# Where ScalarE and VectorE split sums and normalise chunks in an attention and quantised-FFN kernel: three schedules moved

## What was changed

No arithmetic is added or taken out; only places in the order change, and two buffers of the weight sums swap names.

- The weight sums' splits move: the first two from key units 14 and 15 to 12 and 14, the other six from value columns (0,1) to (4,0) to columns (1,0) to (6,1).
- The weight sums' second read buffer is `xin[1]` instead of `xin[0]`, and its first sum buffer `xin[0]` instead of `xin[1]`, so the second read waits for the last chunk's low part, not for that of the one before. The first query chunk (its buffer shares `xin[0]`) is loaded after the seventh store, not after the eighth.
- In the second sequence the splits of the input sums of the first half begin after key unit 8 instead of 4, and the last two go under value columns (0,1) and (0,3).
- In the second sequence chunk 9 is normalised after unit 11, chunk 10 after unit 14, and chunk 11 under value product 0; chunks 12 to 15 each move one product later.

```diff
--- before.py
+++ after.py
@@ -107,9 +107,9 @@
         yy = a2("yy", [128, E], F32)
     ident_f = tf[:, 0, 0:128]
 
-    hw = [t.rearrange("p (o a c) -> p o a c", o=4, a=2) for t in (ln, xin[0].bitcast(BF16))]
+    hw = [t.rearrange("p (o a c) -> p o a c", o=4, a=2) for t in (ln, xin[1].bitcast(BF16))]
     hs = [t.rearrange("p (o c) -> p o c", o=4)
-          for t in (xin[1], tf.rearrange("p q c -> p (q c)")[:, 0:1024])]
+          for t in (xin[0], tf.rearrange("p q c -> p (q c)")[:, 0:1024])]
     tmp = [tmps[:, 0], tmps[:, 1]]
     ln_odd = tmps.rearrange("p a c -> p (a c)").bitcast(BF16)
     ltA = ko.rearrange("p c o a t -> p (c o a t)")[:, 0:8192].rearrange(
@@ -305,21 +305,21 @@
 
-    STAT_AT = [{0: 6, 1: 7, 9: 8, 12: 9}, {7: 8, 9: 9, 11: 10, 13: 11}]
-    HIGH_AT = [{0: 6, 2: 7, 10: 8, 13: 9}, {8: 8, 10: 9, 12: 10, 14: 11}]
+    STAT_AT = [{0: 6, 1: 7, 9: 8, 12: 9}, {7: 8, 10: 9, 13: 10}]
+    HIGH_AT = [{0: 6, 2: 7, 10: 8, 13: 9}, {8: 8, 11: 9, 14: 10}]
 
     SPILL_AT = {7: [0, 1], 8: [2, 3], 10: [4, 5], 11: [6, 7]}
 
-    CHUNK_UNDER = [{k: 10 + k for k in range(6)}, {k: 12 + k for k in range(4)}]
+    CHUNK_UNDER = [{k: 10 + k for k in range(6)}, {k: 11 + k for k in range(5)}]
 
     SUMS_AT = [[{8: [0, 1, 2], 9: [3], 10: [4], 11: [5, 6], 12: [7], 13: [8, 9], 14: [10], 15: [11]},
-                {4: [0, 1], 5: [2], 6: [3, 4], 7: [5], 8: [6, 7], 9: [8], 10: [9, 10], 11: [11],
-                 12: [12, 13], 13: [14], 14: [15]}],
+                {8: [0, 1, 2], 9: [3, 4], 10: [5], 11: [6, 7], 12: [8], 13: [9, 10], 14: [11],
+                 15: [12, 13]}],
                [{0: [0], 1: [1, 2], 2: [3], 3: [4, 5], 4: [6], 5: [7, 8], 6: [9], 7: [10],
                  8: [11, 12], 9: [13], 10: [14, 15]}, {}]]
-    SUMS_UNDER = {(0, 0): 12, (0, 1): 13, (0, 3): 14, (1, 0): 15}
+    SUMS_UNDER = [{(0, 0): 12, (0, 1): 13, (0, 3): 14, (1, 0): 15}, {(0, 1): 14, (0, 3): 15}]
 
@@ -329,8 +329,8 @@
 
-    HW_KG = {14: 0, 15: 1}
-    HW_V = {(0, 1): 2, (1, 0): 3, (1, 3): 4, (2, 2): 5, (3, 1): 6, (4, 0): 7}
+    HW_KG = {12: 0, 14: 1}
+    HW_V = {(1, 0): 2, (1, 3): 3, (3, 1): 4, (3, 3): 5, (5, 1): 6, (6, 1): 7}
 
     def sums_at(s, G, w):
         return SUMS_AT[G][min(s, 1)].get(w, [])
@@ -659,7 +659,7 @@
             if n == 0:
                 wait_lt(SY, 0, NCH - 1)
             elif n == 1:
-                wait_lo(SY, 0, NCH - 2)
+                wait_lo(SY, 0, NCH - 1)
             else:
                 SY.wait_ge(hw_out, 16 * (n - 1))
             for i in range(2):
@@ -697,9 +697,11 @@
                        hw[n % 2].rearrange("p o a c -> p o (a c)"), hw_out)
                     if n + 2 < N_HW:
                         weight_load(n + 2)
+                    if n == N_HW - 2:
+                        load_q(s, 0)
                 SY.wait_ge(hw_out, 16 * N_HW)
-
-            load_q(s, 0)
+            else:
+                load_q(s, 0)
             load_q(s, 1)
             wait_full(SY, "V", s, 1, 6, 3)
             for j in range(EC):
@@ -1295,8 +1297,8 @@
                             weight_hi(HW_V[k, c])
                         if g == 0 and by_products(s, 1) and (k, c) in SUMS_V:
                             sum_hi(s, 1, SUMS_V[k, c])
-                        if s == 0 and g == 0 and (k, c) in SUMS_UNDER:
-                            sum_hi(s, 0, SUMS_UNDER[k, c])
+                        if g == 0 and (k, c) in SUMS_UNDER[min(s, 1)]:
+                            sum_hi(s, 0, SUMS_UNDER[min(s, 1)][k, c])
                         if g == 0 and k in CHUNK_UNDER[min(s, 1)] and c == 1:
                             norm(s, CHUNK_UNDER[min(s, 1)][k])
             nxt = s + 1 < NSEQ
@@ -1628,8 +1630,8 @@
                             weight_lo(HW_V[k, c])
                         if g == 0 and by_products(s, 1) and (k, c) in SUMS_V:
                             sum_lo(s, 1, SUMS_V[k, c])
-                        if s == 0 and g == 0 and (k, c) in SUMS_UNDER:
-                            sum_lo(s, 0, SUMS_UNDER[k, c])
+                        if g == 0 and (k, c) in SUMS_UNDER[min(s, 1)]:
+                            sum_lo(s, 0, SUMS_UNDER[min(s, 1)][k, c])
                         if g == 0 and k in CHUNK_UNDER[min(s, 1)] and c == 2:
                             norm_c(s, CHUNK_UNDER[min(s, 1)][k])
             nxt = s + 1 < NSEQ
```

## The program it belongs to

```python
x = x + _layernorm(attn(_layernorm(x), WQ, WK, WV))          # 16 x 2048 x 1024, float32
x = x + _layernorm(ffn(_layernorm(x), w_int8, weight_scale, bias))

def attn(x, WQ, WK, WV):
    q = jnp.einsum('bse,ke->bsk', x, WQ)
    k = jnp.einsum('bse,ke->bsk', x, WK)
    v = jnp.einsum('bse,ve->bsv', x, WV)
    scores = jnp.einsum('bsk,btk->bst', q, k) * KEY_DIM ** (-0.5)
    masked = jnp.where(jnp.tril(scores) == 0, -jnp.inf, scores)
    return jnp.einsum('bst,btv->bsv', softmax(masked), v)

def ffn(x, w_int8, weight_scale, bias):      # rms norm, quantise per row to 8 bits, dense
    x_q = activation_quant(simple_rms_norm(x))
    return jnp.einsum('bsd,od->bso', x_q, w_int8 * weight_scale) + bias
```

## Baseline

| | |
|---|---|
| measured, median of 3 | 1590.31 us (1589.79 to 1597.38) |
| profiled execution, its own time | 1597.84 us |
| span of the slowest core (core 6) | 1596.5 us |
| spans of the 8 cores | 1582.3 to 1596.5 us |
| TensorE matmul busy | 1521.5 us, 95% |
| VectorE busy | 856.2 us, 54% |
| ScalarE busy | 451.4 us, 28% |
| GpSimd busy | 414.0 us, 26% |
| mean granted TensorE clock, core 6 | 0.987 |

### One profiled run, no edit

How to read it: one execution, slowest core, us unless ns; L and a number is a source line. 1 busy time by engine, 2 the same in 40 slices (tenths; PEclk the granted TensorE clock), 3 DMA queues, 4 the chain that set the end, 5 groups by cost and what they waited for, 6 DMA issues and landing times.

```text
span 1596.5 us, 21896 instructions; the slowest of 8 cores (1582.3 to 1596.5 us)
## 1 busy us (share of the span) xinstructions
PE 1521.5 (95%) x7195; PEld 707.2 (44%) x7312; DVE 856.2 (54%) x1622; ACT 451.4 (28%) x834; POOL 414.0 (26%) x349
## 2 busy tenths in 40 slices
PE   7999999997999999999999889999999999999994
PEld 3444444443444444445444334444444444444442
DVE  5646645412334657566785556622225566657566
ACT  4543453222211112122433355322221221112121
POOL 0315813745210111011321865400020101101021
PEclk9999999999999999999999999999999999999997
DMA  8988897135442343435797399332152533434441
GB/s 247 237 235 257 243 233 195 53 114 173 162 124 54 91 117 74 116 85 134 188 241 179 107 242 259 118 106 88 71 171 53 119 77 88 110 88 98 86 104 53
DMA packets 241888, 223.22 MB, mean 140 GB/s; under 512 B 177008, under 2 KB 189296, under 8 KB 241776
## 3 DMA queue, kind: packets, MB, share of 16 engines
q1 hardware_dynamic: 210784, 141.58, 35.5%
q10 hardware_dynamic: 21920, 47.19, 9.5%
q0 software_dynamic: 9072, 33.03, 6.8%
HBM read 129.50 MB, written 49.28 MB: 112 GB/s over the span
## 4 chain that ended last, share of the span: by engine, by line
PE 61%; DVE 11%; DMA 10%; issue 6%; POOL 5%; ACT 5%; SPq 1%; DVEq 0%; ACTq 0%; POOLq 0%
PE ps L997 7%; PE ps L996 7%; PE ps L998 6%; PE ps L1031 6%; PE ps L1018 5%; PE ps L1019 5%; PE ps L1017 5%; PE ps L949 4%; PE ps L947 3%; PE ps L951 3%; DMA qt<-qn 3%; PE ps L925 2%; PE ps L926 2%; PE ps L927 2%; PE ps L977 2%
## 5 line engine op out<-in xcount | busy, mean ns | idle before, releaser
L872 POOL TENSOR_TENSOR yy<-xc,yy 128x1024 f32<-128x1024 f32 x31 | 72.9, 2352 | 656.1 <-ACT yy L1239 656.1
L997 PE MATMUL ps<-kg,qb 128*128 128x512 bf16 (+3 forms) x640 | 219.2, 347 | 0.7
L996 PE MATMUL ps<-kg,qb 128*128 128x512 bf16 (+3 forms) x626 | 213.9, 346 | 0.8
L998 PE MATMUL ps<-kg,qb 128*128 128x512 bf16 (+3 forms) x626 | 213.6, 346 | 0.0
L1018 PE MATMUL ps<-v,pt 128*128 128x512 bf16 x540 | 204.7, 379 | 1.7 <-issue 0.5
L1019 PE MATMUL ps<-v,pt 128*128 128x512 bf16 x530 | 200.9, 379 | 0.2
L1017 PE MATMUL ps<-v,pt 128*128 128x512 bf16 x520 | 197.1, 379 | 0.6
L1031 PE MATMUL ps<-wfb,qt 128*128 128x512 bf16 x500 | 119.3, 390 | 25.0 <-DMA qt<-qn 23.2
L1097 ACT ACTIVATE stc<-stc,c 128x1 f32<-128x1 f32 x96 | 28.2, 294 | 392.4 <-DVE stc L1508 207.7
L1215 ACT ACTIVATE row<-row,stc 128x1024 f32<-128x1024 f32 (+7 forms) x48 | 43.1, 898 | 244.8 <-DVE stc L1486 244.8
L947 PE MATMUL ps<-ring,v 128*128 128x512 bf16 x248 | 95.6, 385 | 13.6 <-ACT v L1189 7.9
(11 more groups left out here) (219 smaller groups left out, 2809.8 us busy)
## 6 DMA issues: line engine op xcount, KB each, us to landing
ring<-wv_s ACTq DMA_DIRECT2D x56, 512.0 KB, 5.5
qb<-q_s SPq DMA_DIRECT2D x32, 512.0 KB, 4.3
xc<-x POOLq DMA_DIRECT2D x31, 512.0 KB, 4.6
out<-yy POOLq DMA_DIRECT2D x31, 512.0 KB, 5.4
ring<-h_s ACTq DMA_DIRECT2D x26, 512.0 KB, 4.0
xin<-x SPq DMA_DIRECT2D x24, 512.0 KB, 5.2
wv_s<-vso SPq DMA_DIRECT2D x4, 1792.0 KB, 10.4
q_s<-ko SPq DMA_DIRECT2D x12, 512.0 KB, 5.4
```

The lines of the kernel that those rows point to most:

```text
L872: GP.tensor_tensor(yy, xc[i % 2], yy, ALU.add).then_inc(g_o, 1)
L996: T.matmul(ps[:, 0:w], qh, kh, start=(j == 0), stop=False)
L997: T.matmul(ps[:, 0:w], qh, kl, start=False, stop=False)
L998: t = T.matmul(ps[:, 0:w], ql, kh, start=False, stop=(j == EC - 1 and k + 1 < len(ws)))
```

## Expected

The prediction took TensorE to bound the kernel where the change acts; 5 to 13 us plus 11 to 15 us, less some 2 us, made about 22 us, or 1568 us, range 1559 to 1582.

## Timing with the edit

Change in run time: -1.4%.

The changed kernel takes 1570.03 us (median of 4, 1569.18 to 1571.38); the kernel before, on the same chip, 1592.32 us. The ratio is 0.9857, with a 95% interval of 0.9829 to 0.9885, so it is faster by 1.4%, some 22 us.

A forecast was written before the change was run, and what follows sets the result against it.

The forecast's parts named there:

- TensorE stands still because ScalarE sits on splits that GpSimd has not made yet: Around 320 to 440 and 860 to 1020 us: ScalarE waits 24.6 us for weight sums; TensorE waits up to 7.2 us.
- The loss is counted in matmuls, and most of it comes back: At 94 matmuls per 20 us, first stretch loses 13 us (core 6) or 5 (core 2), second 20; most returns.
- The terms of the sum: Both stretches: 5 to 13 us plus 11 to 15 us, less some 2 us, giving about 22 us.
- The 2 us taken off for a late ring read: Some 2 us subtracted from the expected gain for a late ring read or the second query load.
- Four key units must pass before the first input sum is asked for: Second stretch, 860 to 1020 us: four units and their ring refills pass first, returning about 14 of 20 us.
- Spreading the weight splits takes back most of the 5 to 13 us: First stretch, 320 to 440 us: splits over value columns at about GpSimd's and memory's pace recover most of that loss.
- loading the first query chunk earlier gives nothing by itself: Query load after the weight sums: issuing it earlier was given no gain of its own.
- The three chunks and the two late sums are on engines with slack: Under the value products: the moved chunks and sums run on engines with slack there; no size given.
- The other side, waits that only move: GpSimd still paces ScalarE; later norms and splits hold up value products and last chunks' transposes; 1592 us, within 0.5% 0.11.

## Afterwards

### Why the prediction was right

Outcome: 1570.03 us against 1592.32 us, ratio 0.9857 (0.9829 to 0.9885). The main cause is that ScalarE, which in program order copies out of the PSUM banks and issues the ring refills, no longer runs so far behind TensorE that TensorE has to wait: between 860 and 1020 us the cores start 721 to 743 matmuls where they started 660 to 685, and between 320 and 440 us 566 to 577 where they started 502 to 542. Two stretches share the gain: with the weight part alone the kernel took 1581.84 us (ratio 0.9928), with the second sequence's part alone 1578.66 us (0.9911), and the product of the two, 0.984, is within the interval of the whole.

**TensorE stands still because ScalarE sits on splits that GpSimd has not made yet: right.** Before, ScalarE waited 24.6 and 22.7 us in the two buffers' weight splits between 332 and 424 us; after, 0.7 us, while GpSimd waited for the weights' reads as long as before (29.6 us instead of 30.0). TensorE's wait on ScalarE there, 4.7 to 7.2 us by core, is gone. VectorE had a share in the second stretch: of the 4.5 us for which core 6's TensorE waited for a bank, ScalarE's copy took the first 1.5 us, and for the next 2.2 us VectorE, whose subtraction frees the bank, was on its own half of a sum's split and on a copy. No run moves the splits of one engine alone.

**The loss is counted in matmuls, and most of it comes back: right, with a yardstick somewhat off and some luck in the sum.** Core 6 started 502 matmuls between 320 and 440 us and now starts 567; between 860 and 1020 us it started 660 and now starts 721. Counting starts takes in both the waits and the lower clock behind them. But the pace of 94 in 20 us, taken from a third stretch, is not that of either: undisturbed cores now start 576 in the first stretch and 743 in the second, where the prediction had 564 and 752. So core 2 had lost some 8 us in the first and not 5, and core 6 some 18 us in the second and not 20 (estimates from these counts; on core 6, 8 matmuls of the first stretch and 5 of the second are missing from the records, so its own losses are 1 to 2 us smaller than its counts give). The two parts alone gave 10.5 and 13.7 us (1592.31 less 1581.84 and 1578.66 us), where 5 to 13 and about 14 us were expected. The terms of the sum leave 14 to 26 us, and nothing in it says why 22; that the measured difference is 22 too is partly luck. The 2 us taken off for a late ring read were there on core 6 (3.2 us) and hardly elsewhere (at most 1.1 us); on the slowest core no wait in either stretch is left.

**Four key units must pass before the first input sum is asked for: the reason was wrong, though the gain was not.** The prediction let the hold at the fifth unit cost the time. What stood behind the hold was the sixth unit's copy; the fifth's was 11 us late already, from a 12.9 us wait of ScalarE for VectorE. With that one split put back there in the changed kernel, ScalarE waited 7.0 us for it again, and the time stayed at 1569.55 us (ratio 0.9854 to the kernel before). On the slowest core the next three copies came within 1.5 us, in time for their banks; one core of eight lost some 30 matmuls by a ring refill issued late behind the hold, and the mean of the cores rose by 0.9 us. What cost the time was the lag kept up behind it. In the kernel before, the sixth unit's copy also stood behind the second sum, 2.8 us later, and the seventh's behind the third; ScalarE then ran at GpSimd's pace. It came to the fourteenth unit's copy 13 us after TensorE had finished that unit (931.6 against 918.9 us), and the ring read issued just ahead of that copy is what TensorE waited 4.2 us for at 933.3 us. With the old density kept and only begun one unit later, so that the sixth unit's copy stood ahead of every split, the bank wait fell from 3.5 to 6.7 us by core to at most 3.3 us, but ring waits of 4 to 5 us stayed, and 5 us (by the ratios, 0.9888 against 0.9857) to 9 us (by the mean of the cores, 1573.1 against 1563.7 us) of the part's 14 were lost again. That it is the lag, and not only how late the splits begin, rests on the single split put back and on the times of the copies; no run keeps the early start and thins out the splits behind it in full.

**Spreading the weight splits takes back most of the 5 to 13 us, and loading the first query chunk earlier gives nothing by itself: the first is wrong as it stands, and the second hid why.** The load has no wait of its own before, where on core 6 the scores start at 423.2 us and the chunk, asked for at 415.6 us, lands some 4 us later. But new places alone, with the load left behind the last store, took 1596.23 us beside 1593.80 us (ratio 1.0022, 1.0005 to 1.0039): the value products ended 11 to 17 us earlier on the four cores read, and TensorE then stood for 8.0 to 12.5 us at the first score, waiting for the query chunk. With the places, the earlier load and the swapped buffers together the kernel took 1581.84 us beside 1592.31 us. So the new places give their gain only with the earlier load; neither line of the sum should have been written without asking what the next stage needs when it starts 10 to 15 us sooner. The load by itself was not run, nor were the places and the load without the buffer swap, so that the load gives nothing alone stays argued from the trace of before, and the swap's share stays open.

**The three chunks and the two late sums are on engines with slack: right as far as was tried.** With all chunks normalised where they were, and only the sums moved, the mean of the cores' spans was 1572.9 us, against 1572.5 us with the chunks moved too and 1586.0 us before, so moving the chunks neither costs nor gives much. The slowest core's times (1583.5 against 1578.66 us, overlapping intervals) don't settle more. The two late sums were not tried by themselves; in the changed kernel TensorE has no wait on ScalarE between 860 and 1020 us on any core.

**The other side, waits that only move: it was real in one place.** The kernel with only the weight splits' new places is just that case, in the first sequence, at 1596 us, and with the load moved too the wait is gone. In the second sequence the moved splits and chunks held up nothing but one ring read, of 0.2 to 3.2 us on five cores, that had no wait before.

**The lower clock.** In the kernel before, behind the 4.5 us wait for a bank, TensorE's matmuls started 0.43 us apart instead of 0.216 us for some 4.2 us, the level of 1.2 GHz instead of 2.4 GHz; over the stretch the granted clock was 0.96 before and 1.00 after. Half of those 4.2 us is lost too, so a wait of 4.5 us cost some 6.6 us, by this estimate. The page "TensorE: Matmul & The Clock Gate" of the Trainium skill, section "What's actually happening", says that the reduced rate is the default and that activity releases it; the trace agrees, with full spacing back at 895.4 us.

### To carry to other kernels

When an engine that frees buffers also has work that waits for a third engine, read how far it runs behind the engine that it serves, unit by unit, and not only its longest wait: here a single hold of 7 us cost 0.9 us in the mean of the cores when the units right behind it were light, and short holds under every unit cost most of 14 us. Look also at the engine that the wait names: the bank was freed by VectorE, behind ScalarE. A moved wait is only gained when the next stage's loads are issued as much earlier; list what the stage behind the gap needs, and from when, before taking the sum. Losses of a matmul engine are best counted in matmuls started per window, on more than one core, and against an undisturbed window of the same stage: here the pace was 94 in 20 us in one stage, 96 in another.

### What was not expected of the hardware

Short waits did not bring the clock down. In the run with the old density one unit later, core 3 had eight TensorE waits between 860 and 1020 us, 8.8 us in all and none over 2.2 us, and a granted clock of 1.00; in the kernel before, 11.3 us in three waits of 4.5, 2.6 and 4.2 us on core 6 came with 0.96. So three long waits cost clock that eight short ones of nearly the same sum did not. The lengths of the waits don't settle it alone, though. In the kernel before with the whole weight part, core 3 had waits of up to 3.6 us there, 9.1 us in all, and a granted clock of 0.96; with nothing but the weight splits' new places, core 0 had waits of up to 3.7 us, 9.8 us in all, and 1.00. What made the difference, no run here shows.
